# A layer kernel with attention and eight experts: the routing of part 0 at one operation per step over four sequences, its sends two sequences later, bias shifts and logits two per step

## Chip, cores and metric

One core of a Trainium2 chip. The metric is the device time of one execution in microseconds.

## The reference

A gated recurrent layer, then a transformer layer with two of eight experts per token, over 32 sequences of 256 tokens of 128 numbers:

```python
x = x + recurrent(layernorm(x))            # associative scan in logs, DIM_INNER = 192
z = layernorm(x)
# the layer that is added: x <- x + layer(z)
h = layernorm(z) * g1 + b1
q, k, v = h @ Wq, h @ Wk, h @ Wv           # 16 heads of 8
attn = softmax(q k^T / sqrt(8)); z = z + (attn v) @ Wo
m = layernorm(z) * g2 + b2
probs = softmax(m @ Wg); wts, idx = top_k(probs, 2); wts /= sum(wts)
h1 = gelu(einsum('td,edf->etf', m, W1) + b1); ye = einsum('etf,efd->etd', h1, W2) + b2
out = x + z + sum over the two chosen experts of wts * ye
```

All 8,192 tokens are routed: each goes to two experts, in rows of a table in memory (`expert_in`) that is ordered by expert in blocks of 256 rows.

## The kernel before

The program is written by hand, engine by engine: each engine has its own list of instructions and waits for semaphores of the others. Stages in order of time: the recurrent layer (to about 130 us), layer norm and q, k, v (to about 204), attention over 32 sequences (to about 710), the expert stage in blocks of 256 rows (to about 990), the sum of the two expert outputs.

Attention runs over sequences b = 0 to 31 in 16 steps each (one head per step, c = 0 to 15; step t = 16b + c). In a step PE does both halves of two score products (`scores`): the transposed ones of step t, which ScalarE turns into exponentials (`exp_step`, two PSUM banks), and plain ones 26 steps ahead, whose row maxima DVE takes (`max_chunk`, three PSUM banks). Every four steps PE multiplies by the values (`pv`). The rest of the work hangs on named steps: transposes, normalization and output projection of the sequence before (`ctx_t`, `ctx_norm`, `ctx_n`, `ctx_o`, `ctx_add`), transposes of the maxima (`max_t`), which ScalarE copies out (`max_evac`) and SP writes into the next sequence's operand.

Into the same steps go pieces of the expert stage. Sequences 2 to 9 each have a bias shift for one expert (`b1_shift`, four matmuls of one column, added by DVE in `b1_add`); POOL's `split_weight` waits for it, and what POOL does in the same turn of its loop is queued behind: in turns 6, 10, ... the second layer norm of eight tiles (`moments5`, `normed5`), in the next turn `hi5` and `lo5`. PE transposes the normed tiles (`tp5_group`, c = 13), ScalarE copies them (`mt_evac`), and in sequences 7, 8, 11, 12, ..., 31, 32 PE computes router logits (`logits`, four tiles of eight columns), which DVE copies out (`read_logits`).

The tokens are routed in two parts of 16 sequences. Part 0 has its logits by sequence 20 (`ROUTE0`). `route(0)` on DVE is a generator of 37 operations in a fixed order: 16 of them (two choices, one-hot codes, running counts), then, after two matmuls on PE (`counts`), 21 more (starts of the experts' rows, row numbers `idx`, table of blocks `blke`, weights). Two are taken per step. When `idx` is there, POOL sends each of 32 tiles to its two rows, 64 indirect DMAs (`scatter`), each at a step of attention (`scatter_step`) and in the order of POOL's loop. SP starts to load expert blocks when all logits are done and part 0's sends have landed. Part 1 is routed after attention.

Of the kernel before, what the change touches and what calls it, by code (L numbers as in the profile page):

```python
# [16 lines left out]
NB, SL = 32, 256  # L17
# [46 lines left out]
def layer_kernel(nc, x, w_hg, b_hg, w_out, b_out, h0, g1, be1, g2, be2, wq, wk, wv, wo, wg, w1, b1,  # L64
# [8 lines left out]
    with ctx:  # L73
# [417 lines left out]
        def _(pool):  # L491
# [199 lines left out]
            def scatter_step(i):  # L691
                first = 16 * (ROUTE0 + 2) + 4
                return first + i * (16 * NB - 4 - first) // (2 * HN)
# [3 lines left out]
            def scatter_due(before):  # L697
                i = sent[0]
                if i < 2 * HN and scatter_step(i) < before:
                    if i == 0:  # L700
                        pool.wait_ge(mh_ready, OCT0[1])
                        pool.wait_ge(idx_ready, 1)
                    pool.wait_ge(st_done, scatter_step(i) + 1)
                    scatter(i // 2, i % 2)
                    sent[0] += 1
                    return True
                return False
# [22 lines left out]

            pool.wait_ge(norm_last, 1)
            nc.gpsimd.tensor_tensor(rr[1][:, 0, :], vv[1][:, 0, :], mhalf[:, 0, :], ALU.pow).then_inc(rs_last, 1)
            lo5(LAST)
            pool.wait_ge(mh_ready, NO)
# [27 lines left out]
        def _(act):  # L762
# [126 lines left out]
            for b in range(NB + 1):  # L889
                for c in range(16):  # L890
                    if b < NB:
                        exp_step(16 * b + c)
                    if c == 0 and group_at(b - 7) is not None:
                        mt_evac(group_at(b - 7))
                    if c == 2 and b == ROUTE0 + 1:
                        exp_gate(0)
                    if b > 0 and c == 3:
                        ctx_evac(b - 1)
                    if b + 1 < NB and c == 8:
                        max_evac(b + 1)  # L900
                    if b > 0 and c == 10:
                        cnt_evac(b - 1)
# [39 lines left out]
        def _(dve):  # L942
# [304 lines left out]
            for b in range(NB + 1):  # L1247
                for c in range(16):
# [4 lines left out]
                    if c == 4 and 2 <= b < 2 + NE:  # L1253
                        b1_add(b - 2)
                    if c == 5 and group_at(b - 7) is not None:
                        read_logits(group_at(b - 7))
                    if b == ROUTE0 and 6 <= c < 14 or b == ROUTE0 + 1 and c >= 6:
                        next(first_route, None)
                        next(first_route, None)
                    if b == ROUTE0 + 1 and c == 5:  # L1260
                        next(first_route)
# [74 lines left out]
        def _(pe):  # L1336
# [167 lines left out]
            def b1_shift(k):  # L1504
                pe.wait_ge(wst_in[k % 2], 16 * (k // 2 + 1))
                pe.wait_ge(x3_ready, k + 1)
                for c in range(FC):
                    last = mm(bank[7][:, 256 + FC * k + c:256 + FC * k + c + 1], wst[k % 2][:, P * c:P * c + P],
                              aff[:, 3:4])
                last.then_inc(b1_done, 1)  # L1510
# [30 lines left out]
            def logits(k, dst, mt):  # L1541
                pe.wait_ge(mt_ready, k + 1)
                for t in range(4):
                    last = mm(dst[:, NE * t:NE * t + NE], mt[:, P * t:P * t + P], wgs[:, :])
                last.then_inc(lg_done, 1)
# [14 lines left out]
            for t in range(16 * NB + 16):  # L1560
# [5 lines left out]
                if c == 3 and 2 <= b < 2 + NE:  # L1566
                    b1_shift(b - 2)
                if c == 3 and group_at(b - 7) is not None:
                    pe.wait_ge(x3_ready, b - 1)
                    pe.wait_ge(lg_read, group_at(b - 7))  # L1570
                    logits(group_at(b - 7), bank[7][:, 288:288 + 4 * NE], MT)
                if c == 3 and b == ROUTE0 + 1:
# [6 lines left out]
                if b + 1 < NB and c == 7:  # L1579
# [4 lines left out]
                    if b == ROUTE0 + 1:  # L1584
# [139 lines left out]
```

## Time and profile before

| | us |
|---|---|
| median of 3 runs | 1090.25 (1088.21 to 1096.7) |
| the profiled execution | 1088.48, its span 1086.7 |
| mean granted TensorE clock | 0.868 |
| PE busy, DVE busy | 805.1, 807.1 |
| ScalarE busy, POOL busy | 582.9, 529.5 |

Busy times are for the whole span, over stages with different limits. The granted clock is a share of 2.4 GHz; its two levels are 1.00 and 0.50, and a number between is a mean over a stretch that had both. A duration is that of one instruction; what an engine waited for stands in brackets behind it.

### The profile page before, as it was taken

How to read it: one execution, taken by the hardware profiler on the slowest of the kernel's cores; microseconds unless marked ns; L12 is line 12 of the kernel's file. 1: busy time of each engine (PE TensorE's matmuls, PEld its weight loads, DVE VectorE, ACT ScalarE, POOL GpSimd, SP SyncE). 2: the span in 40 equal slices, each digit the busy share in tenths (PEclk: the TensorE clock that was granted, in tenths of full speed). 3: DMA queues.
4: the chain of work that ended last, by engine and by line, in shares of the span. 5: the costliest groups of instructions: out<-in, count | busy, mean ns of one | idle time of the engine just before them, and what ended most of it. 6: DMA issues, size and time to landing. Idle time of an engine off the chain costs nothing.

```text
span 1086.7 us, 25396 instructions
## 1 busy us (share of the span) xinstructions
PE 805.1 (74%) x8366; PEld 486.2 (45%) x8367; DVE 807.1 (74%) x1600; ACT 582.9 (54%) x1198; POOL 529.5 (49%) x669
## 2 busy tenths in 40 slices
PE   3587566788989888887888687848888999994000
PEld 2355444334444444443333333436777888874000
DVE  7788689788767988889858675056888888888521
ACT  6754278467656777776457567324444554542000
POOL 9500099302252726150365847317676146665774
PEclk9999789789888999998679979558999999998555
DMA  7820024211111122111011210004444444443422
GB/s 182 317 78 1 1 88 159 108 51 50 50 40 37 56 60 60 31 32 31 18 41 57 64 43 24 23 20 94 114 111 116 95 111 123 126 123 103 121 76 64
DMA packets 132074, 84.19 MB, mean 77 GB/s; under 512 B 54521, under 2 KB 117629, under 8 KB 131983
## 3 DMA queue, kind: packets, MB, share of 16 engines
q1 hardware_dynamic: 123790, 66.20, 21.3%
q0 software_dynamic: 8192, 16.79, 5.7%
q8 instruction: 55, 0.90, 0.3%
q14 instruction: 37, 0.30, 0.1%
HBM read 30.25 MB, written 41.94 MB: 66 GB/s over the span
## 4 chain that ended last, share of the span: by engine, by line
PE 56%; DVE 11%; issue 10%; POOL 9%; ACT 8%; another core or an unknown queue 1%; DMA 1%; ACTq 0%; POOLq 0%; DVEq 0%
PE bank L1338 53%; ACT arena L854 5%; POOL HT L756 3%; POOL Z L756 3%; DVE arena L1101 2%; DVE arena L1037 2%; PE bank L1518 2%; PE bank L1342 1%; POOL rr L496 1%; DVE QK L1294 1%; POOL xh L500 1%; DVE mom L956 1%; DVE Z L1021 1%; ACT arena L764 1%
## 5 line engine op out<-in xcount | busy, mean ns | idle before, releaser
L1101 DVE TENSOR_REDUCE arena<-bank 128x2 f32<-128x512 f32 x512 | 330.0, 685 | 86.3 <-PE bank L1338 73.3
L854 ACT ACTIVATE arena<-bank 128x512 f32<-128x512 f32 x512 | 286.1, 594 | 160.2 <-PE bank L1338 144.2
L1338 PE MATMUL bank<-QK 32*128 32x256 f16 (+1 forms) x2048 | 185.6, 295 | 68.4 <-ACT arena L854 42.7
L1338 PE MATMUL bank<-w2p,QK 128*128 x1280 | 220.5, 247 | 1.4 <-DVE arena L1301 1.4
L929 ACT ACTIVATE arena<-bank,b1s 128x256 f32<-128x256 f32 x320 | 125.2, 475 | 129.2 <-PE bank L1338 96.2
L688 POOL DMA_INDIRECT expert_in<-HT,idx x128 | 133.7, 1044 | 99.3 <-PE bank L1338 57.3
L1338 PE MATMUL bank<-arena,w1h 128*128 128x256 f16 x640 | 168.3, 279 | 10.8 <-issue 5.2
L1338 PE MATMUL bank<-arena,VA 128*32 128x256 f32 x2048 | 154.3, 424 | 0.7 <-ACT arena L854 0.7
L1338 PEld LDWEIGHTS bank<-QK 32*128 32x128 f16 (+1 forms) x2048 | 52.3, 94 | 203.8 <-ACT arena L854 151.3
L1338 PEld LDWEIGHTS bank<-w2p,QK 128*128 128x128 f16 x1280 | 124.8, 98 | 11.6 <-issue 1.7
L1296 DVE TENSOR_TENSOR QK<-arena,QK 128x1024 f16<-128x1024 f32 x80 | 100.4, 1256 | 2.7
L756 POOL DMA_INDIRECT Z<-expert_out,idx x64 | 65.6, 1025 | 67.5 <-DMA expert_out<-arena 37.2
L1338 PE MATMUL bank<-arena,w1l 128*128 128x256 f16 x320 | 88.8, 278 | 11.9 <-issue 11.3
L1294 DVE CAST QK<-arena 128x1024 f16<-128x1024 f32 x80 | 63.7, 796 | 32.3 <-ACT arena L929 31.5
L1338 PEld LDWEIGHTS bank<-arena,VA 128*32 128x32 f32 x2048 | 57.0, 117 | 59.5 <-issue 32.7
L756 POOL DMA_INDIRECT HT<-expert_out,idx x64 | 67.9, 1061 | 28.8 <-issue 18.9
L496 POOL TENSOR_TENSOR rr<-vv,mhalf 128x8 f32<-128x8 f32 (+1 forms) x16 | 36.3, 2271 | 91.0 <-DVE vv L973 90.7
L1342 PE MATMUL bank<-cst,xh 128*128 128x128 f32 x192 | 39.4, 348 | 53.3 <-POOL xh L500 30.1
L607 POOL COPY VA<-HT 128x128 f32<-128x128 f32 x64 | 16.8, 293 | 118.2 <-PE bank L1338 118.1
L1338 PEld LDWEIGHTS bank<-arena,w1h 128*128 x640 | 63.3, 99 | 23.7 <-issue 14.9
L1338 PE MATMUL bank<-arena 64*128 64x128 f32 (+2 forms) x672 | 66.5, 299 | 9.4 <-DVE arena L1060 9.3
L1301 DVE TENSOR_REDUCE arena<-bank 128x256 f32<-128x512 f32 x80 | 54.8, 685 | 11.9 <-PE bank L1338 7.5
(158 smaller groups left out, 1146.7 us busy)
## 6 DMA issues: line engine op xcount, KB each, us to landing
QK<-qk_parts SPq DMA_DIRECT2D x96, 128.0 KB
expert_in<-arena SPq DMA_DIRECT2D x40, 256.0 KB, 3.3
expert_out<-arena SPq DMA_DIRECT2D x80, 128.0 KB
qk_parts<-arena SPq DMA_DIRECT2D x16, 512.0 KB, 2.8
X<-x SPq DMA_DIRECT2D x8, 512.0 KB, 5.9
wst<-w SPq DMA_DIRECT2D x16, 256.0 KB, 2.8
out<-arena SPq DMA_DIRECT2D x16, 256.0 KB
expert_in<-HT,idx POOLq DMA_INDIRECT x128
```

What stands on the lines that cost most here:

```text
L496: nc.gpsimd.tensor_tensor(rr[j % 2][:, 0:n, :], vv[j % 2][:, 0:n, :], mhalf[:, 0:n, :], ALU.pow)\
L688: pool.indirect_dma_start(xs, bass.IndirectOffsetOnAxis(idx[:, k, n:n + 1], 0), MHL[:, n, :], None).then_inc(scattered[n // HN], 16)
L756: pool.indirect_dma_start(gat[k][:, n, :], None, ys[0:BS * BLK0[part + 1], :], bass.IndirectOffsetOnAxis(idx[:, k, n:n + 1], 0))\
L854: nc.scalar.activation(PT[t % 8], bank[3 + t % 2][:, :], ACT.Exp, scale=DH ** -0.5)\
L929: last = nc.scalar.activation(G32[s][:, BS * c:BS * c + BS], bank[2 + 2 * s + c // 2][:, BS * (c % 2):BS * (c % 2) + BS], ACT.Gelu_apprx_t ...
L1037: V.tensor_tensor_scan(ot[j % 2][:, c, t], ag[s][:, t], zg[s][:, t], h0g[:, c:c + 1], ALU.mult, ALU.add).then_inc(scan_done, 1)
L1101: V.tensor_reduce(nmax[n % 2][:, :, 4 * j + g], bank[u % 3][:, :].rearrange("p (q t) -> p q t", q=2), AX.X, ALU.max, negate=True).then_inc ...
L1294: V.tensor_copy(GH[q], G32[q % 2]).then_inc(gh_own, 1)
L1296: V.tensor_tensor(GL[q], G32[q % 2], GH[q], ALU.subtract).then_inc(gl_ready, 1)
L1301: V.tensor_reduce(YB[s], bank[6 + s][:, :].rearrange("p (h k d) -> p h d k", h=2, k=2), AX.X, ALU.add) .then_inc(yb_ready, 1)
L1338: return nc.tensor.matmul(dst, lhsT, rhs, start=start, stop=stop)
L1342: last = nc.tensor.transpose(bk[:, P * t:P * t + P], src[:, t0 + t, :], ident)
```

## The change

Four things move; no operation is added or taken away. Routing of part 0 takes one operation per step: 16 in steps 6 of sequence 20 to 5 of sequence 21, then, with `counts` and the exponential of part 0 one sequence later, 21 from step 5 of sequence 22. The sends begin at step 384 (sequence 24) instead of 356, every 2.4 steps; those left at the end go out before and after POOL's last power (`rs_last`) and after the last `lo5`. The bias shift's four matmuls go two each into steps 0 and 1, before all four in step 3. The logits' four tiles go two each into steps 3 and 4, before all in step 3. Reads of them, the transposes of the maxima and their copy move by one step, and `b1_add` waits for the logits where a sequence has both.

```diff
@@ POOL
             def scatter_step(i):
-                first = 16 * (ROUTE0 + 2) + 4
-                return first + i * (16 * NB - 4 - first) // (2 * HN)
+                return 16 * (ROUTE0 + 4) + i * 12 // 5
...
-                    pool.wait_ge(st_done, scatter_step(i) + 1)
+                    pool.wait_ge(st_done, min(scatter_step(i), 16 * NB - 1) + 1)
...
+            for _ in range(5):
+                scatter_due(32 * NB)
             pool.wait_ge(norm_last, 1)
             nc.gpsimd.tensor_tensor(rr[1][:, 0, :], vv[1][:, 0, :], mhalf[:, 0, :], ALU.pow).then_inc(rs_last, 1)
+            for _ in range(4):
+                scatter_due(32 * NB)
             lo5(LAST)
+            while scatter_due(32 * NB):
+                pass
@@ ScalarE
-                    if c == 2 and b == ROUTE0 + 1:
+                    if c == 2 and b == ROUTE0 + 2:
                         exp_gate(0)
...
-                    if b + 1 < NB and c == 8:
+                    if b + 1 < NB and c == 9:
                         max_evac(b + 1)
@@ DVE
-                    if c == 4 and 2 <= b < 2 + NE:
+                    if c == 5 and 2 <= b < 2 + NE:
+                        if group_at(b - 7) is not None:
+                            dve.wait_ge(lg_done, group_at(b - 7) + 1)
                         b1_add(b - 2)
-                    if c == 5 and group_at(b - 7) is not None:
+                    if c == 6 and group_at(b - 7) is not None:
                         read_logits(group_at(b - 7))
-                    if b == ROUTE0 and 6 <= c < 14 or b == ROUTE0 + 1 and c >= 6:
+                    if 16 * ROUTE0 + 6 <= 16 * b + c < 16 * ROUTE0 + 22 or 16 * ROUTE0 + 37 <= 16 * b + c < 16 * NB:
                         next(first_route, None)
-                        next(first_route, None)
-                    if b == ROUTE0 + 1 and c == 5:
-                        next(first_route)
@@ PE
-            def b1_shift(k):
-                pe.wait_ge(wst_in[k % 2], 16 * (k // 2 + 1))
-                pe.wait_ge(x3_ready, k + 1)
-                for c in range(FC):
+            def b1_shift(k, half):
+                if half == 0:
+                    pe.wait_ge(wst_in[k % 2], 16 * (k // 2 + 1))
+                    pe.wait_ge(x3_ready, k + 1)
+                for c in range(FC // 2 * half, FC // 2 * half + FC // 2):
...
-                if c == 3 and 2 <= b < 2 + NE:
-                    b1_shift(b - 2)
-                if c == 3 and group_at(b - 7) is not None:
+                if c < 2 and 2 <= b < 2 + NE:
+                    b1_shift(b - 2, c)
+                if c in (3, 4) and group_at(b - 7) is not None:
                     pe.wait_ge(x3_ready, b - 1)
                     pe.wait_ge(lg_read, group_at(b - 7))
-                    logits(group_at(b - 7), bank[7][:, 288:288 + 4 * NE], MT)
-                if c == 3 and b == ROUTE0 + 1:
+                    logits(group_at(b - 7), bank[7][:, 288:288 + 4 * NE], MT, range(2 * c - 6, 2 * c - 4))
+                if c == 3 and b == ROUTE0 + 2:
                     pe.wait_ge(x3_ready, b - 1)
                     counts(0, bank[7][:, 320:320 + 2 * NE])
...
-                if b + 1 < NB and c == 7:
+                if b + 1 < NB and c == 8:
...
-                    if b == ROUTE0 + 1:
+                    if b == ROUTE0 + 2:
                         pe.wait_ge(cnt_read, 1)
                     max_t(b + 1)
```

## Rows read from the trace of the kernel before

**Rows 1.** The page: busy times, and granted TensorE clock in 40 slices of 27.2 us.
```profile
PE 805.1 (74%) x8366; PEld 486.2 (45%) x8367; DVE 807.1 (74%) x1600; ACT 582.9 (54%) x1198; POOL 529.5 (49%) x669
...
PEclk9999789789888999998679979558999999998555
```
**Rows 2.** Windows, sequences 16, 19, 20 to 23: us, five engines' busy, PEclk, DMA, GB/s.
```profile
454.10:466.60 12.50, 10.73 (x150) 4.59 (x144) 12.30 (x28) 9.73 (x20) 3.66 (x11) 1.00 0.11 34
...
479.10:492.30 13.20, 12.21 (x158) 6.00 (x154) 11.13 (x21) 10.51 (x20) 2.83 (x3) 1.00 0.11 32
...
492.30:512.10 19.80, 15.47 (x178) 6.74 (x174) 17.77 (x37) 11.96 (x23) 0.52 (x2) 0.86 0.07 21
512.10:532.10 20.00, 16.04 (x146) 6.61 (x146) 17.51 (x45) 10.37 (x21) 3.66 (x11) 0.67 0.08 23
532.10:548.20 16.10, 13.80 (x122) 5.44 (x122) 11.94 (x24) 8.69 (x17) 9.74 (x13) 0.63 0.11 29
548.20:569.00 20.80, 16.90 (x157) 7.38 (x154) 11.42 (x21) 10.63 (x20) 11.62 (x13) 0.67 0.18 52
```
**Rows 3.** Timeline of DVE in sequences 20 and 21: start, us, instruction.
```profile
499.93 0.41 DVE L1169 TENSOR_REDUCE arena<-arena 128x32 f32<-128x256 f32 x1
...
501.56 0.68 DVE L1101 TENSOR_REDUCE arena<-bank 128x2 f32<-128x512 f32 x1
502.16 0.41 DVE L1173 TENSOR_TENSOR arena<-arena,cst 128x256 f32<-128x256 f32 x1
...
511.64 0.42 DVE L1191 TENSOR_TENSOR arena<-arena 128x256 f32<-128x256 f32 x1
...
520.04 0.16 DVE L1195 COPY arena<-bank 128x16 f32<-128x16 f32 x1
...
534.28 0.19 DVE L1239 TENSOR_TENSOR wts<-arena,wts 128x32 f32<-128x32 f32 x1
```
**Rows 4.** Timeline of PE: a bias shift, a seam, logits.
```profile
260.71 1.05 PE L1338 MATMUL bank<-aff,wst 128*128 128x1 f32 x8
...
471.22 0.39 PE L1338 MATMUL bank<-QK 32*128 32x256 f16 x4 [0.67 <-ACT arena L854]
...
483.40 1.06 PE L1338 MATMUL bank<-wgs,arena 128*128 128x8 f32 x8
```
**Rows 5.** Windows, sequences 3, 5, 7 and 8, all with bias shifts.
```profile
256.90:269.60 12.70, 11.61 (x158) 5.56 (x150) 11.06 (x21) 9.79 (x20) 2.92 (x5) 1.00 0.19 54
...
283.70:299.20 15.50, 14.32 (x158) 6.47 (x154) 12.68 (x29) 9.84 (x20) 2.92 (x5) 0.78 0.16 44
...
312.00:334.00 22.00, 19.22 (x170) 9.86 (x170) 11.54 (x22) 10.52 (x20) 11.32 (x16) 0.69 0.11 32
334.00:351.00 17.00, 15.80 (x170) 8.01 (x170) 11.47 (x23) 10.70 (x21) 5.23 (x6) 0.80 0.14 40
```
**Rows 6.** Timeline of POOL and PE in sequence 6: split, normed tiles, their transposes.
```profile
304.31 0.69 POOL L621 TENSOR_SCALAR wst<-wst,aff 128x512 f32<-128x512 f32 x1 [12.13 <-PE bank L1338]
...
310.60 6.22 POOL L669 TENSOR_SCALAR xh<-Z,mean,rr 128x128 f32<-128x128 f32 x8
...
313.78 0.66 PE L1342 MATMUL bank<-cst,xh 128*128 128x128 f32 x4 [2.58 <-POOL xh L669]
```
**Rows 7.** Waits from 495 to 705 (total, times, longest); ScalarE and POOL timelines.
```profile
ACT arena L854 <- remote: 14.0, 5, 3.8
...
557.90 1.08 ACT L854 ACTIVATE arena<-bank 128x512 f32<-128x512 f32 x2 [2.52 <-remote]
...
622.35 0.95 POOL L688 DMA_INDIRECT expert_in<-HT,idx  x1 [0.30 <-issue]
```
**Rows 8.** Timeline of POOL and SP after the last step of attention.
```profile
711.55 1.67 POOL L732 TENSOR_TENSOR rr<-vv,mhalf 128x8 f32<-128x8 f32 x1 [19.55 <-DVE vv L973]
...
719.03 2.12 POOL L680 TENSOR_TENSOR HT<-xh,HT 128x1024 f16<-128x1024 f32 x1 [5.81 <-ACT HT L764]
720.82 21.39 SPq L467 DMA_TRANSPOSE arena<-expert_in  x8
```

More of the change, by code:

```diff
@@ L1502, in max_t @@
                 last.then_inc(nmt_done, 1)
-            def b1_shift(k):
-                pe.wait_ge(wst_in[k % 2], 16 * (k // 2 + 1))
-                pe.wait_ge(x3_ready, k + 1)
-                for c in range(FC):
+            def b1_shift(k, half):
[3 more added lines that the diff above has]
+                for c in range(FC // 2 * half, FC // 2 * half + FC // 2):
                     last = mm(bank[7][:, 256 + FC * k + c:256 + FC * k + c + 1], wst[k % 2][:, P * c:P * c + P],
                               aff[:, 3:4])
-                last.then_inc(b1_done, 1)
+                if half == 1:
+                    last.then_inc(b1_done, 1)
             def ctx_t(b):
@@ L1539, in tp5_group, with logits @@
                 transposes(bank[6], xh[j % 2], 4 * g).then_inc(tp5, 1)
-            def logits(k, dst, mt):
-                pe.wait_ge(mt_ready, k + 1)
-                for t in range(4):
+            def logits(k, dst, mt, tiles=range(4)):
+                if tiles[0] == 0:
+                    pe.wait_ge(mt_ready, k + 1)
+                for t in tiles:
                     last = mm(dst[:, NE * t:NE * t + NE], mt[:, P * t:P * t + P], wgs[:, :])
-                last.then_inc(lg_done, 1)
+                if tiles[-1] == 3:
+                    last.then_inc(lg_done, 1)
             def counts(part, dst):
```

## The prediction

> **What bounds the kernel now.** I read the page first. No engine is busy over three quarters of the span, and the row of granted TensorE clock is not flat: in slices 19 to 21 (489 to 570 us) it falls to 8, 6 and 7 tenths [rows 1]. So I cut the attention loop into its sequences, from one `ctx_add` to the next, with the view of windows. A sequence without extra work takes 12.5 us, one with logits 13.2 us, both at full clock (1.00 is the 2.4 GHz level, 0.50 the 1.2 GHz one). The four in which the routing of part 0 runs and its first sends go out take 19.8, 20.0, 16.1 and 20.8 us [rows 2]. Undisturbed they would be 13.2 + 12.5 + 12.5 + 13.2 = 51.4; they are 76.7, so 25.3 us are lost there. That is where the change works.
>
> Why they are long: the timeline of DVE shows it. A `max_chunk` holds DVE 0.60 us to the next start (501.56 to 502.16), and two routing operations follow in each step; from 499.93 to 512.10 stand 16 operations, 7 chunks and one `ctx_norm` (0.73), so the 16 cost 12.17 - 4.2 - 0.73 = 7.2 us [rows 3]. A step then takes 1.5 us where PE wants 12.5/16 = 0.78. PE waits for the score banks that DVE has yet to read, and its granted clock falls to the lower level while it so waits: 0.86, 0.67, 0.63, 0.67 in the four rows [rows 2]. Low time is twice the missing clock times the length: 5.5 + 13.2 + 11.9 + 13.7 = 44 us.
>
> What low time costs is read before the routing, where DVE isn't the limit: a sequence with a bias shift is 12.70 us at 1.00 and 15.50 us at 0.78, that is 2.8 us for 6.8 us of low time, 0.41 us per us [rows 5]. In a sequence that is low all through, x = 12.5 + 0.41x, x = 21.2 us, 1.33 us per step. That is longer than what DVE needs with one operation, so low time and DVE's lateness cover each other.
>
> **The change part by part.**
>
> *Routing, one operation per step.* No operation is removed: 16 run in the 16 steps from step 6 of sequence 20, the other 21 in 21 steps from step 5 of sequence 22. First stretch: 16 chunks x 0.60 + 7.2 + one `ctx_norm` 0.73, one `ctx_add` 0.34, six statistics at about 0.2 (DVE is busy 12.30 us in a sequence with eight of them, 11.13 in one without) [rows 2] = 19.1 us of DVE against 12.5 us of PE: 6.6 us late. Second stretch: most operations are small; from 520.04 to 534.67 stand 10 chunks, 2 statistics, a norm, an add and 0.7 us of idle beside the 21, which leaves about 6.5 us for them [rows 3]. 21 x 0.60 + 6.5 + two norms 1.46 + 0.34 + 0.1 = 21.0 us against 21 x 0.78 + 0.65 for the logits = 17.0: 4.0 us late. Together 10.6 us if nothing is absorbed. Three score banks let PE run up to two steps ahead, 1.5 us in each stretch, so the lower end is 7.6. To this comes low time. With L us low, the four sequences go from 62.0 us (L = 0) to 4 x 21.2 = 84.8 (all low, DVE covered), in proportion 62.0 + 0.27 L. (For the routing of before, whose 7.2 + 6.5 us of operations I count as late, the same way gives 44 + 24.7 at full clock for the other 1.92 sequences + 0.48 x 13.7 + 2.5 for a freeze = 77.8; it is 76.7.) The step is now 1.05 us with an operation, not 1.5, so PE waits 0.27 instead of 0.7 us per step. I take L = 15, a third of before, near the small end, since in regular sequences PE waits 0.67 us for ScalarE at a seam and stays at 1.00 [rows 2, 4]. Sum for the four: 66.0 us, 10.7 less than now; bounds 51.4 + 7.6 = 59.0 (17.7 less) and 84.8 (8.1 more).
>
> *Sends two sequences later.* 64 sends at 2.4 steps each as before (2.375), from step 384 instead of 356. POOL sends about 6.7 per sequence in both. After `normed5` (6.2 us for eight tiles) it is behind and sends back to back, 0.96 us each with 0.30 between. In such runs, and only there, all engines freeze: ACT's `exp` waited five times, 14.0 us in all, for a source the trace can't name, the longest 3.8 us, right after the send at 622.35 [rows 7]. The first of these five (2.5 us, at 558) lies in the fourth of the four sequences and belongs to the sends that move away; the other four hang on octets 5 and 6, which stay. What is new is the end: sends 53 to 63 fall due at or after the last step. Eight go out back to back, 8 x 1.26 = 10 us from 700, where POOL now idles 19.55 us until the last power at 711.55; three go between that and `lo5`, 3.8 us into 5.81 us of idle [rows 8]. So as issue time they cost nothing; if the attention ended 1.5 us sooner against them, the power would be late by so much. The last lands about 720, and SP starts the expert loads, which wait for it, at 720.82 for another reason, the last logits. What they can cost is a freeze on the chain that sets the end: 0 to 7.6 us (twice the longest), I take one mean freeze, 14.0/5 = 2.8 us.
>
> The Trainium skill ("Runtime: NRT & Kernel Launch", Instruction fetch mechanics) says that each sequencer fetches its instructions by its own DMA queue in blocks of 16 KiB, mostly hidden. By "hidden" alone the tail's 2.8 us would be 0; that the freezes are late fetches no run here shows.
>
> *Bias shifts, two per step at steps 0 and 1.* POOL's `split_weight` waits for them (12.13 us idle until 304.31), and in sequence 6 the statistics of octet 0 are queued behind it; `xh` comes at 310.60, and PE stands 2.58 us for it [rows 6]. After that wait PE's clock falls: sequence 7 takes 22.0 us at 0.69, sequence 8 17.0 at 0.80 [rows 5]. Now the shift ends some 2.2 us earlier in the sequence (two steps and the half), so the wait falls to about 0.5: I count 2.0 us. The low time behind it, 13.6 + 6.8 = 20.4 us or 8.4 us of price, may go or stay, as sequences 7 and 8 keep shifts and logits with their narrow matmuls, only spread; I count half, 4.2 us (bounds 0 and 8.4). Sequence 5's own fall (2.8 us) I leave: it may come in any sequence with a shift, or in none; bounds 2.8 less to 5 more. The eight instructions take 1.05 us of PE, and half of them now fills the 0.67 us wait after step 0 [rows 4]; a sequence with shifts costs 0.2 us over one without, so this is at most 8 x 0.2 = 1.6 us.
>
> *Logits, two tiles per step at steps 3 and 4.* 1.06 us of PE in both [rows 4]. Steps 4 and 5 no longer pair, which adds about 0.2 in each of 14 sequences; the maxima's transposes, one step later, let steps 7 and 8 pair, which gives back 0.1 to 0.2 in all. Bounds: 9 less (14 x the 0.65 that logits cost now) and 3 more; nearest to the rows is zero for shifts and logits together, and I take zero. The new wait of DVE at step 5 for the logits holds only `b1_add` of sequences 7 and 8; chunk 5 is behind those matmuls on PE anyway, so it is free. Were it not, the chunks behind it would hold PE's score banks.
>
> **Sum**, from the profiled execution's own 1088.5 us (span 1086.7): 1088.5 - 10.7 + 2.8 - 2.0 - 4.2 = 1074.4, so 1074 us. The median of the runs shown, 1090.25, is 1.8 above that execution; about 1% (11 us) is what a measurement can tell from no change.
>
> **The rivals.**
>
> *The clock falls as before* (chance 0.25). Routing still makes PE wait in every step, and 44 us stay low: 62.0 + 0.27 x 44 = 73.9, only 2.8 less than now; 1088.5 - 2.8 + 2.8 - 6.2 = 1082 us. For it: the first stretch still has DVE 6.6 us late. Against: PE's wait per step is under half.
>
> *It falls through all four* (0.12), the one that ends slower. Place: step 6 of sequence 20 to the end of 23; price 84.8 - 76.7 = 8.1 us; it decides from 67 us of low time on, where 62.0 + 0.27 x 67 = 80.1 is over 76.7 by the 3.4 us that the early gain (6.2) has over the tail's freeze (2.8). With 2.8 and -6.2 as in the sum, 1093 us, without the early gain 1099. For it: low time follows PE's waits, and these now last four sequences. Against: in the second stretch small operations cost DVE only 0.2 us a step. The Trainium skill ("TensorE: Matmul & The Clock Gate", A second HAM failure mode) tells of a kernel whose frequent short idles between groups of matmuls made the gate swing; the trace agrees at two operations per step, and by that page spreading would lengthen the swing.
>
> *Full clock in all four and after octet 0* (0.08): 1088.5 - 17.7 + 2.8 - 2.0 - 8.4 = 1063 us.
>
> *The change doesn't do what it says at the end* (0.05): two freezes in the tail, 7.6 instead of 2.8, on an otherwise right sum: 1079 us.
>
> *The forecast*, 1066 to 1082 us, has 0.50.
>
> **How the numbers follow.** The range 1062 to 1091 takes in the forecast, the first and the last rival, and the third where it is over 1062; it leaves out the rival that ends slower and the lower half of the third, together 0.16. Faster by over 1%, under 1079, is 0.45 of the forecast's 0.50, the 0.08 of full clock and 0.02 of the tail's rival, 0.55. Slower, over 1101, is half of the second rival, 0.06, where neither the early gain comes nor the tail's freeze stays single. Within 1% is the other 0.39.
>
> **What would show it.** Sequences 20 to 23 should take about 16, 16, 14.5 and 16 us with granted clock above 0.85; DVE's steps there should show one chunk and one operation, 1.05 us. No freeze in 23; sends at 700 to 710 and POOL's last power still at the end of the last statistics. PE's wait for octet 0 should be under 1 us and sequence 7 under 18 us. The prediction is wrong if the clock in 20 to 23 stays below 0.75, if the power waits behind sends, or if sequences with logits or shifts take over 13.5 us at full clock.

## The result and the profile after

The changed kernel takes 1065.85 us in the median of 10 runs (1062.19 to 1067.49), the kernel before 1097.35 us over the 10 runs beside it (1088.21 to 1107.11). The ratio is 0.9711, 95% interval 0.9674 to 0.9748: faster by 2.9%. The forecast of 1074 us had the direction and its range holds the result, but it is 8 us too long: the median lies just below the band of 1066 to 1082 us to which the forecast gave half its chance, and two of its terms are far from what they measure.

The profiled execution of the changed kernel takes 1060.18 us (span 1058.4, mean granted clock 0.89). That of before, against which the sum was made, took 1088.48, one of the shortest of its kernel; so the traces differ by 28.3 us where the medians differ by 31.5.

The page after the change answers to [rows 1]. A slice is 26.5 us now, and the three from 476 to 556 us, in which routing runs, read 9, 9 and 8 tenths where they read 8, 6 and 7.

```profile
PE 792.3 (75%) x8366; PEld 483.4 (46%) x8367; DVE 806.3 (76%) x1600; ACT 583.7 (55%) x1198; POOL 529.0 (50%) x669
...
PEclk9999889969999999999989697569999999998555
```

Windows of the kernel before, from one `ctx_add` to another (sequences 2 to 19, sequences 24 to 32), not shown ahead; columns as in [rows 2]:

```profile
244.10:492.30 248.20, 223.17 (x2708) 105.61 (x2700) 206.11 (x390) 181.23 (x349) 101.32 (x156) 0.94 0.16 46
569.00:708.30 139.30, 112.30 (x1186) 51.10 (x1182) 78.68 (x153) 84.11 (x160) 80.43 (x105) 0.85 0.14 41
```

The same after the change, with sequences 5, 7, 8, 20 to 23 and 27 by themselves. They answer to [rows 2, 5]:

```profile
246.70:478.70 232.00, 210.61 (x2708) 100.89 (x2700) 205.89 (x390) 181.39 (x349) 101.35 (x156) 1.00 0.17 49
...
284.90:297.60 12.70, 11.56 (x158) 5.61 (x150) 12.40 (x29) 9.83 (x20) 2.92 (x5) 1.00 0.18 54
310.30:324.40 14.10, 13.80 (x169) 7.22 (x166) 11.56 (x23) 10.52 (x20) 9.11 (x13) 1.00 0.16 49
324.40:338.00 13.60, 13.20 (x168) 6.99 (x170) 11.38 (x23) 10.70 (x21) 5.23 (x6) 1.00 0.17 50
478.70:495.20 16.50, 13.99 (x178) 6.54 (x174) 14.70 (x30) 11.96 (x22) 0.52 (x2) 1.00 0.10 25
495.20:511.00 15.80, 12.79 (x130) 5.24 (x130) 15.56 (x35) 9.15 (x18) 3.50 (x11) 0.78 0.10 27
511.00:526.30 15.30, 13.15 (x174) 6.03 (x166) 14.32 (x29) 10.58 (x21) 9.98 (x13) 1.00 0.10 29
526.30:544.00 17.70, 15.82 (x146) 7.43 (x142) 14.87 (x33) 10.31 (x20) 0.52 (x2) 0.71 0.08 24
544.00:680.10 136.10, 114.97 (x1182) 52.06 (x1174) 78.81 (x154) 84.28 (x160) 87.46 (x112) 0.82 0.15 45
585.30:605.10 19.80, 17.77 (x146) 8.00 (x138) 11.66 (x22) 10.64 (x20) 13.62 (x16) 0.62 0.19 58
```

So the 28.3 us of span went: 16.2 in sequences 2 to 19, which now hold full clock throughout; 11.5 in 20 to 23 (76.7 to 65.2); 3.2 in 24 to 32; and 2.6 were given back ahead of the first `ctx_add` (244.13 to 246.74), where no edit lies. After the last `ctx_add` nothing changed (378.4 and 378.3 us). That last stretch is not as steady as this pair makes it look: in the kernels below with the tail of one of these two it takes 380.8 to 386.3 us, so some us of any difference between two single executions can lie there.

Timelines of PE, DVE, POOL and SP after the change: transposes of octet 0, the first eight tiles that are normed together (the answer to [rows 6]), two steps of routing ([rows 3]), two integer operations of routing with what POOL does beside them, and the tail ([rows 8]):

```profile
309.87 0.66 PE L1346 MATMUL bank<-cst,xh 128*128 128x128 f32 x4 [0.34 <-POOL xh L669]
...
490.95 0.69 DVE L1106 TENSOR_REDUCE arena<-bank 128x2 f32<-128x512 f32 x1
491.56 0.41 DVE L1182 TENSOR_TENSOR arena<-arena 128x256 f32<-128x256 f32 x1
492.00 0.69 DVE L1106 TENSOR_REDUCE arena<-bank 128x2 f32<-128x512 f32 x1
...
517.89 1.10 DVE L1203 TENSOR_SCALAR cntn<-arena 128x8 int32<-128x8 f32 x1
520.35 0.85 DVE L1205 TENSOR_SCALAR cntn<-cntn 128x8 int32<-128x8 int32 x1
...
517.92 1.04 POOL L676 CAST HT<-xh 128x1024 f16<-128x1024 f32 x1
519.05 2.13 POOL L680 TENSOR_TENSOR HT<-xh,HT 128x1024 f16<-128x1024 f32 x1
...
683.31 1.67 POOL L733 TENSOR_TENSOR rr<-vv,mhalf 128x8 f32<-128x8 f32 x1 [1.96 <-DVE vv L978]
690.80 2.12 POOL L680 TENSOR_TENSOR HT<-xh,HT 128x1024 f16<-128x1024 f32 x1 [2.05 <-ACT HT L769]
...
692.58 5.24 SPq L467 DMA_TRANSPOSE arena<-expert_in  x4
```

PE's wait for octet 0 fell from 2.58 to 0.34 us. A routing step takes 1.05 us. In the tail POOL still waits for DVE's last statistics (1.96 us, before 19.55) and again ahead of `lo5` (2.05 us, before 5.81): the late sends fit into its idle time.

The waits from 478 to 716 us answer to [rows 7], where ACT had waited 14.0 us in five freezes, waits whose source the profile gives only as `remote`:

```profile
ACT arena L859 <- remote: 1.2, 2, 0.9
```

One sign that the prediction named against itself did show: sequences 7 and 8, which hold both shifts and logits, take 14.0 and 13.6 us at full clock, over its 13.5.

### The profile page after: what moved, and what is told of

The parts are those of the page before. It is cut to its first block, busy times and chain, and to the rows that moved or that the text cites. A ratio compares the mean times of both kernels' runs of the same rounds, so it can differ in the third digit from the quotient of the medians.

```text
span 1058.4 us, 25424 instructions
## 1 busy us (share of the span) xinstructions
PE 792.3 (75%) x8366; PEld 483.4 (46%) x8367; DVE 806.3 (76%) x1600; ACT 583.7 (55%) x1198; POOL 529.0 (50%) x669
## 4 chain that ended last, share of the span: by engine, by line
PE 57%; issue 11%; POOL 10%; DVE 10%; ACT 8%; DMA 1%; ACTq 0%; another core or an unknown queue 0%; POOLq 0%; DVEq 0%
PE bank L1342 52%; ACT arena L859 4%; POOL Z L761 3%; POOL HT L761 3%; PE bank L1524 2%; DVE arena L1042 2%; POOL xh L500 2%; POOL rr L496 2%; PE bank L1346 1%; ACT arena L769 1%; DVE QK L1298 1%; PE bank L1531 1%; DVE arena L1106 1%; ACT arena L934 1%; DVE Z L1026 1%
## 5 line engine op out<-in xcount | busy, mean ns | idle before, releaser
L1342 PE MATMUL bank<-QK 32*128 32x256 f16 (+1 forms) x2048 | 181.4, 286 | 54.1 <-ACT arena L859 32.4
L1342 PE MATMUL bank<-arena,VA 128*32 128x256 f32 x2048 | 149.3, 413 | 0.7 <-ACT arena L859 0.7
L1342 PEld LDWEIGHTS bank<-w2p,QK 128*128 128x128 f16 x1280 | 124.3, 98 | 13.2 <-issue 3.7
L1342 PE MATMUL bank<-arena,w1l 128*128 128x256 f16 x320 | 88.4, 276 | 12.7 <-issue 12.5
L1298 DVE CAST QK<-arena 128x1024 f16<-128x1024 f32 x80 | 62.5, 782 | 31.8 <-ACT arena L934 29.4
L1342 PEld LDWEIGHTS bank<-arena,w1h 128*128 x640 | 63.0, 99 | 22.9 <-issue 14.6
L1305 DVE TENSOR_REDUCE arena<-bank 128x256 f32<-128x512 f32 x80 | 54.8, 685 | 13.5 <-PE bank L1342 7.7
```

The costliest lines, as they stand in the source:

```text
L1298: V.tensor_copy(GH[q], G32[q % 2]).then_inc(gh_own, 1)
L1305: V.tensor_reduce(YB[s], bank[6 + s][:, :].rearrange("p (h k d) -> p h d k", h=2, k=2), AX.X, ALU.add) .then_inc(yb_ready, 1)
L1342: return nc.tensor.matmul(dst, lhsT, rhs, start=start, stop=stop)
```

## The experiments

The theory: three causes act each in its own stretch, the early pieces (through POOL's wait in sequence 6), the routing's density and the sends. The rivals: one cause, such as the bursts of narrow matmuls or the way the stage ahead of the loop ends, is behind the rest. All lengths here are differences of the starts of `ctx_add` in DVE's timeline, in each kernel's one profiled execution; ratios are to the runs of before on the same chip.

```
kernel                median   ratio (95%)              first    seqs   seqs    seqs    seqs
                       us                               ctx_add  2-8    2-19    20-23   24-32
before                   -                              244.13   106.9  248.2   76.7    139.3
after                 1065.85  0.9711 (0.9674-0.9748)   246.74    91.3  232.0   65.2    136.1
e1 early pieces       1076.35  0.9797 (0.9728-0.9866)   246.52    91.3  233.3   75.3    139.2
e2 routing and sends  1079.45  0.9818 (0.9726-0.9909)   244.53   106.8  248.2   63.3    139.4
e3 POOL's order       1093.51  0.9944 (0.9899-0.9990)   252.79    96.2  237.6   76.4    139.0
e4 half rate          1064.88  0.9697 (0.9623-0.9770)   246.45    91.2  232.0   63.1    136.0
e5 shift at step 0    1085.52  0.9858 (0.9787-0.9929)   246.46    89.0  231.3   76.8    139.4
e6 shift in halves    1104.70  1.0065 (1.0022-1.0108)   252.14   109.3  250.7   76.8    140.0
e7 logits, maxima     1093.17  0.9926 (0.9890-0.9962)   248.10   100.9  241.9   75.1    138.8
e8 sends late         1096.17  0.9955 (0.9911-0.9999)   249.27   104.4  249.9   69.1    140.4
e9 after, shift whole 1066.47  0.9726 (0.9678-0.9774)   243.92    89.8  230.3   63.2    138.8
e10 three edits       1064.14  0.9700 (0.9660-0.9739)   245.92    88.5  229.0   61.7    137.4
e11 sends after loop  1123.42  1.0236 (1.0166-1.0305)   247.92    91.3  232.1   65.2    121.2
e12 paced sends       1057.04  0.9602 (0.9554-0.9650)   246.45    91.3  231.8   61.3    140.2
```

**e1 and e2: the change in two.** e1 has the shifts, the logits and the maxima of the change, with routing and sends as before; e2 the reverse.

```diff
# e1: undone from the change
-                return 16 * (ROUTE0 + 4) + i * 12 // 5
+                first = 16 * (ROUTE0 + 2) + 4
+                return first + i * (16 * NB - 4 - first) // (2 * HN)
...
-                    if 16 * ROUTE0 + 6 <= 16 * b + c < 16 * ROUTE0 + 22 or 16 * ROUTE0 + 37 <= 16 * b + c < 16 * NB:
+                    if b == ROUTE0 and 6 <= c < 14 or b == ROUTE0 + 1 and c >= 6:
+                        next(first_route, None)
                         next(first_route, None)
# e2: undone from the change
-                if c < 2 and 2 <= b < 2 + NE:
-                    b1_shift(b - 2, c)
-                if c in (3, 4) and group_at(b - 7) is not None:
+                if c == 3 and 2 <= b < 2 + NE:
+                    b1_shift(b - 2)
+                if c == 3 and group_at(b - 7) is not None:
```

> Only the bias shifts, logits and the transposes of the maxima move; routing and sends stay as before. Two independent gains (my theory): sequences 2 to 19 take about 232 us instead of 248 with the granted clock at 1.00 in all of them, the four routing sequences still 75 to 78 us; ratio to before 0.980 to 0.987. Rival, the early gain was the luck of one execution and the routing carries the change: clock falls again in two or three of sequences 2 to 9, 245 us or more, ratio 0.995 to 1.005.

> Only routing and sends change; shifts, logits and maxima stay at their old steps. My theory: the four routing sequences take 64 to 68 us instead of 76.7, sequences 2 to 19 lose 10 to 18 us to the lower clock as before, ratio 0.986 to 0.993. Rival, routing is the whole lever: ratio 0.975 or less. Rival, routing gains nothing without the new steps of the rest: four sequences over 74 us, ratio above 0.997.

Windows of e1 (first two) and e2, sequences 2 to 19 and 20 to 23:

```profile
246.50:479.80 233.30, 212.06 (x2708) 101.22 (x2699) 206.25 (x390) 181.49 (x349) 101.44 (x156) 0.99 0.17 49
479.80:555.10 75.30, 60.58 (x600) 25.98 (x596) 58.91 (x124) 41.65 (x79) 25.57 (x38) 0.77 0.11 32
...
244.50:492.70 248.20, 223.20 (x2708) 105.77 (x2700) 206.22 (x391) 181.20 (x349) 101.31 (x156) 0.94 0.16 46
492.70:556.00 63.30, 55.09 (x602) 24.46 (x604) 58.62 (x125) 41.38 (x80) 14.94 (x27) 0.84 0.10 27
```

Both gave at least what was expected, 2.0% and 1.8%, and both intervals lie below 1 and reach into the ranges expected. In the traces each part acts almost wholly in its own stretch: e1 takes 14.9 us out of sequences 2 to 19 (with one fall of the clock, in 12) and 1.4 out of 20 to 23, e2 takes nothing out of the first and 13.4 out of the second. The intervals of the ratios are too wide to say whether the parts add up exactly.

**e3: POOL's wait.** The kernel before, where in turn 6 the second norm goes ahead of the split:

```diff
-                if b - 2 < 2 * NE:
+                if b - 2 < 2 * NE and b != 6:
                     split_weight(b - 2)
...
                     normed5(j, 1)
+                if b == 6:
+                    split_weight(b - 2)
```

> The kernel before with one change: in turn 6 of POOL's loop the second layer norm of octet 0 runs ahead of the weight split that waits for the bias shift, so PE no longer stands 2.58 us for it. If that wait makes the clock fall behind it (what I predicted), sequences 7 and 8 take 28 to 33 us instead of 39 and the ratio is 0.991 to 0.996. If the narrow matmuls in step 3 make it fall (rival), the wait goes but sequences 7 and 8 still show a clock under 0.85 each and 36 us or more; ratio 0.997 to 1.001.

Windows of e3, sequences 7 and 8:

```profile
316.60:332.10 15.50, 14.60 (x166) 7.22 (x162) 11.44 (x23) 10.53 (x20) 6.01 (x7) 0.89 0.15 45
332.10:349.00 16.90, 15.90 (x168) 8.31 (x170) 11.38 (x22) 10.67 (x21) 5.24 (x6) 0.80 0.14 40
```

Sequence 7 falls from 22.0 to 15.5 us, sequence 8 stays at 16.9 [rows 5]. So the fall in 7 hangs in good part on the wait and the fall in 8 does not. Sequences 4 and 5 had no fall here either, though their shifts are untouched; the loop's start was 8.7 us later. So of the 10.7 us that sequences 2 to 8 are shorter, 4.0 are not the wait's doing.

**e5 and e6: place or halves.** Both are the kernel before with the shifts alone changed; e5 keeps the four matmuls together and moves them, e6 leaves them in place and halves them.

```diff
# e5
-                if c == 3 and 2 <= b < 2 + NE:
+                if c == 0 and 2 <= b < 2 + NE:
                     b1_shift(b - 2)
# e6 (b1_shift in halves as in the change, b1_add at c == 5)
-                if c == 3 and 2 <= b < 2 + NE:
-                    b1_shift(b - 2)
+                if c in (3, 4) and 2 <= b < 2 + NE:
+                    b1_shift(b - 2, c - 3)
```

> The kernel before with one edit: each sequence's four shift matmuls stay together but stand at step 0 of the sequence instead of step 3. POOL's split_weight waits for them, so POOL's turn of sequence 6 ends some 3 us earlier. Theory of the wait: PE's wait for octet 0 in sequence 6 falls from 2.58 us to under 1 us, sequence 7 falls from 22.05 to about 15.4 us as in the run where POOL's order was changed, and the ratio is 0.991 to 0.996. Rival (the halving is what counts): the wait is shorter, but sequences 4 and 5 keep 14.1 and 15.5 us and sequence 7 stays above 18 us; ratio 0.996 to 1.000.

> The kernel before with one edit: the four shift matmuls two each at steps 3 and 4, the add of the bias at step 5. Theory of the burst: the falls of the clock in sequences 4 and 5 (14.12 and 15.51 us) come from four narrow matmuls in one step; both fall to 12.7 us, sequence 7 stays above 20 us, because octet 0 comes as late as before; ratio 0.995 to 0.998. Rival (those falls depend on how the stage ahead of the loop ended, since they were absent with whole shifts where that stage ended 8.7 us later): the two sequences follow the first context add, 12.7 us each where it comes at 246 us or later, 14 to 15.5 us where it comes at 244 us, and the ratio is 0.999 to 1.002.

Windows of e5, sequences 2, 7 and 8:

```profile
246.50:259.00 12.50, 11.49 (x156) 5.57 (x150) 11.20 (x22) 9.74 (x20) 2.93 (x5) 1.00 0.20 56
...
309.10:322.30 13.20, 12.97 (x164) 6.96 (x162) 11.22 (x23) 10.52 (x20) 8.70 (x12) 1.00 0.17 53
322.30:335.40 13.10, 12.78 (x168) 6.80 (x170) 11.14 (x22) 10.65 (x21) 5.25 (x6) 1.00 0.18 52
```

Windows of e6, sequences 2, 5 and 7:

```profile
252.10:265.10 13.00, 11.99 (x158) 5.75 (x154) 11.31 (x21) 9.86 (x20) 2.93 (x5) 1.00 0.20 54
291.10:307.10 16.00, 14.80 (x158) 6.74 (x152) 12.92 (x30) 10.00 (x20) 2.93 (x5) 0.79 0.16 44
...
321.60:344.10 22.50, 21.07 (x170) 10.25 (x170) 11.62 (x22) 10.64 (x20) 9.99 (x14) 0.62 0.11 31
```

So the early gain lies in the place, not in the halves. At step 0 the whole shift costs nothing (12.5 us, as long as a sequence without one), no fall is left in sequences 2 to 10, and 2 to 19 take 231.3 us, less than in the changed kernel, with one fall in 11 (14.5 us). Halves in the old place cost more (13.0 against 12.7 us), leave falls in four sequences (5, 6, 7 and 8; before 4, 5, 7 and 8), and the kernel is slower than before by 0.65% (0.22 to 1.08). So both theories of e6 fell: not the burst, and not the loop's start alone, which at 252.14 still had falls in 5 and 6. Over all kernels: with the shift at steps 0 or 0 and 1 (after, e1, e4, e5, e9 to e12) none has a fall in sequences 2 to 6; with it at step 3 (before, e2, e3, e6, e7, e8) five of six have two or three there, in changing sequences, and all six are long in 7 and 8. The place is not all of it: with the whole shift at step 0 and the logits in halves, sequence 7 still fell in e9 (14.8 us) and e12 (16.2 us at 0.79), not in e10, and single falls in 11, 12 or 15 (e1, e5, e8) stand where no shift is.

**e7: logits and maxima alone.** The kernel before with these pieces of the change; readout, add of the bias and copy of the maxima move a step later with them.

```diff
-                if c == 3 and group_at(b - 7) is not None:
+                if c in (3, 4) and group_at(b - 7) is not None:
...
-                    logits(group_at(b - 7), bank[7][:, 288:288 + 4 * NE], MT)
+                    logits(group_at(b - 7), bank[7][:, 288:288 + 4 * NE], MT, range(2 * c - 6, 2 * c - 4))
...
-                if b + 1 < NB and c == 7:
+                if b + 1 < NB and c == 8:
```

> The kernel before with one edit: the four logits matmuls two each at steps 3 and 4, with the readout and the row of maxima a step later as in the change. Theory: the wait for octet 0 stays at 2.6 us and sequence 7 above 18 us; sequence 8 falls from 16.94 to about 13.6 us; logits sequences of later octets cost 0.08 us more each and plain ones 0.17 us less; ratio 0.996 to 0.999. Rival (the logits bursts make the fall in sequence 7): sequences 7 and 8 both fall to about 14 us; ratio 0.988 to 0.992.

Windows of e7, sequences 7 and 8:

```profile
314.90:332.10 17.20, 16.40 (x168) 8.08 (x166) 11.65 (x22) 10.66 (x20) 9.04 (x13) 0.80 0.13 40
332.10:349.00 16.90, 16.00 (x170) 7.67 (x170) 11.61 (x22) 10.89 (x21) 5.23 (x6) 0.80 0.14 40
```

A miss: sequence 8 stays long, so the logits' halves do not mend it either; and PE waited not 2.6 but 0.28 us for octet 0 here, because falls in 5 and 6 (13.9 and 15.2 us) had delayed PE itself, and 7 and 8 fell all the same, 7 to 17.2 us. Plain sequences took 12.35 instead of 12.52 us and logits sequences 13.25 instead of 13.17, as expected. The whole gains 0.7%, more than expected.

**e8: the sends alone.** The kernel before with the change's `scatter_step` and its order of sends in the tail; the routing stays at two per step.

```diff
-                first = 16 * (ROUTE0 + 2) + 4
-                return first + i * (16 * NB - 4 - first) // (2 * HN)
+                return 16 * (ROUTE0 + 4) + i * 12 // 5
```

> The kernel before with one edit: the sends of part 0 start two sequences later and run into the tail, as in the change; the routing stays two operations per step in sequences 20 and 21. Theory: sequences 20 and 21 stay at about 19.8 and 20.0 us; sequences 22 and 23, which hold no routing operation in this order, lose what the sends cost there, from 16.1 and 20.8 to about 15 and 16 us, and the rest of the loop is longer or shorter by no more than 3 us; ratio 0.994 to 0.998. Rival (the low clock of 22 and 23 is what routing left behind): all four sequences stay within 1 us, ratio 0.999 to 1.003. Second rival (the late sends hurt the tail): the loop's last sequences and the stretch after the last context add grow by over 3 us, ratio above 1.001.

Windows of e8, sequences 20 to 23:

```profile
499.20:519.00 19.80, 15.44 (x176) 6.74 (x174) 17.76 (x38) 12.02 (x23) 0.53 (x2) 0.86 0.07 21
519.00:538.90 19.90, 16.08 (x146) 6.61 (x146) 17.40 (x44) 10.28 (x21) 8.60 (x17) 0.67 0.08 23
538.90:555.10 16.20, 13.88 (x122) 5.43 (x122) 12.00 (x25) 8.76 (x17) 5.47 (x7) 0.62 0.09 26
555.10:568.30 13.20, 12.20 (x156) 5.99 (x154) 11.13 (x22) 10.52 (x20) 0.53 (x2) 1.00 0.10 32
```

Sequences 20 to 22 are those of [rows 2] to 0.1 us, so the two sends that stood in 22 cost nothing there, where about 1 us was expected, and the rival of a low clock left behind by the routing fits 22; sequence 23 falls from 20.8 to 13.2 at full clock. So of the 13.4 us that e2 takes out of the four, the sends' leaving is 7.6 and the spreading of routing, undone last, 5.8 (69.1 to 63.3).

**e11: no sends in the loop.** The changed kernel, all sends held back to the loop's last step and the tail.

```diff
-                return 16 * (ROUTE0 + 4) + i * 12 // 5
+                return 16 * NB + 2
```

> The changed kernel with all sends of part 0 held back until the last step of attention, so that they run one after another in the tail: 64 x 1.26 = 81 us of POOL there, of which about 25 us is idle now, so the whole is some 40 to 60 us longer. What counts is sequences 24 to 31. Theory (sends make the long sequences): 26 to 28 and 31, now 15.6, 19.8, 14.3 and 21.2 us, fall to 13 to 14 us each, some 17 us less in all, and no engine waits for an unnamed source. Rival (octets 5 and 6 make them long by their own work): they stay within 1 us each.

Windows of e11, sequences 26, 27, 30 and 31:

```profile
570.50:582.90 12.40, 10.70 (x146) 4.67 (x138) 11.03 (x21) 9.63 (x19) 10.04 (x13) 1.00 0.12 34
582.90:598.90 16.00, 15.20 (x156) 7.13 (x154) 11.54 (x22) 10.55 (x20) 0.53 (x2) 0.79 0.09 27
624.50:635.60 11.10, 9.42 (x120) 3.97 (x108) 6.08 (x12) 8.52 (x18) 9.99 (x13) 1.00 0.01 2
635.60:653.10 17.50, 15.99 (x120) 7.05 (x120) 1.40 (x4) 10.89 (x20) 0.00 (x0) 0.70 0.01 1
```

The sends cost sequences 24 to 32 14.9 us. Of that 13.3 lie in the four that norm an octet or transpose it (26, 27, 30, 31: 70.3 to 57.0, for 34 sends) and 1.6 in four others (24, 25, 28, 29: 52.6 to 51.0, for 19 sends). No wait for an unnamed source is left between 478 and 666 us, so the freezes in the loop come with the sends. Sequences 27 and 31 stay at 16.0 and 17.5 us below full clock, for another reason than the sends; 26 to 28 and 31 lose 11.8 us of the 17 that were expected. In the tail the sends cost far more: the stretch after the last `ctx_add` is 77.3 us longer (455.6 against 378.3), the span 63.6.

The sends alone do not make a freeze, though. POOL's timeline in e11 has its 64 sends in one run, the first and the last of them here:

```profile
658.58 1.25 POOL L688 DMA_INDIRECT expert_in<-HT,idx  x1 [23.89 <-PE bank L1342]
...
738.58 0.96 POOL L688 DMA_INDIRECT expert_in<-HT,idx  x1 [0.30 <-issue]
```

After the second each starts 1.26 to 1.27 us behind the one before, and POOL is held up nowhere, while the other engines have little to do; in the loop before the change POOL itself stood 1.1 to 1.5 us in three of the five freezes. What else a freeze needs is open.

**e4, e9, e10: a better routing and shift.** e4 is the changed kernel with the first 16 operations in every second step. e9 is the changed kernel with the whole shift at step 0 (as in e5). e10 has both, and the two integer operations three steps later. The new line shown is e10's; e4's ends in `16 * ROUTE0 + 37 <= 16 * b + c < 16 * NB` as in the change, without the three steps left free:

```diff
-                    if 16 * ROUTE0 + 6 <= 16 * b + c < 16 * ROUTE0 + 22 or 16 * ROUTE0 + 37 <= 16 * b + c < 16 * NB:
+                    if 16 * ROUTE0 + 6 <= 16 * b + c < 16 * ROUTE0 + 37 and c % 2 == 0 or 16 * b + c == 16 * ROUTE0 + 37 or 16 * ROUTE0 + 41 <= 16 * b + c < 16 * NB:
```

> The changed kernel, with the first 16 routing operations in every second step (from step 6 of sequence 20 to step 4 of sequence 22) instead of every step. If DVE being late is what is left there (my theory), PE waits less and keeps its clock: sequences 20 and 21 take 14 to 15 us each instead of 16.4 and 15.9, the four 60 to 63 us instead of 65.3; ratio to before 0.966 to 0.970, 2 to 4 us under the changed kernel. Rival, any routing in the loop costs its own duration: the four stay at 65 us and ratio 0.971.

> The changed kernel with one edit: the four shift matmuls whole at step 0 instead of two each at steps 0 and 1. Theory (earliness is what pays, halving costs): sequences with a shift fall from 12.71 to 12.4 to 12.5 us, octet 0 comes as early as in the changed kernel, sequences 7 and 8 stay at 13 to 14 us with full clock, first to last context add of sequences 2 to 19 takes 229 to 231 us instead of 232.0; ratio to before 0.967 to 0.971. Rival (halving is what keeps the clock up): falls return in at least one of sequences 4 to 8, 2 to 10 us in all; ratio 0.973 to 0.980.

> The changed kernel with three edits: the shift whole at step 0, routing's first 16 operations one in every second step, and routing's two integer operations on the block counts three steps later, behind POOL's cast and difference of octet 3. Theory: the two integer operations take 0.2 us each instead of 1.10 and 0.85, sequences 20 to 23 take 61 to 63.5 us instead of 65.2, and with the shift the whole is 3 to 6 us shorter than the changed kernel; ratio to before 0.964 to 0.969. Rival (the two operations are slow for another reason, or the clock falls elsewhere for it): sequences 20 to 23 stay at 64 to 66 us, ratio 0.969 to 0.973.

Timeline of DVE in e10, the two integer operations:

```profile
517.07 0.16 DVE L1203 TENSOR_SCALAR cntn<-arena 128x8 int32<-128x8 f32 x1
517.87 0.16 DVE L1205 TENSOR_SCALAR cntn<-cntn 128x8 int32<-128x8 int32 x1
```

Each edit does in the trace what it was to do: shift sequences take 12.35 instead of 12.71 us, the two operations 0.16 us each instead of 1.10 and 0.85, and sequences 20 to 23 take 61.7 instead of 65.2. That is 6.5 us in these two stretches, but 1.3 of it goes back in 24 to 32 and 5.3 after the last `ctx_add` (383.6 against 378.3 us), and the 3 to 6 us that were expected of the whole did not come: the medians, 1064.88, 1066.47 and 1064.14, can't be told from the changed kernel's. Alone, e4 takes sequences 20 and 21 to 14.6 and 15.5 us and the four to 63.1, just over the 60 to 63 expected. In e9 a fall in sequence 7 (14.8 us at 0.88) gave a part back.

**e12: paced sends.** e10 with nine sends due in each of 24, 25, 28 and 29, three to six in the others, and 16 after the last step:

```diff
+            paced = [16 * (ROUTE0 + 4 + s) + 16 * i // n
+                     for s, n in enumerate((9, 9, 3, 4, 9, 9, 4, 6)) for i in range(n)]
...
-                return 16 * (ROUTE0 + 4) + i * 12 // 5
+                return paced[i] if i < len(paced) else 16 * NB + 2 * (i - len(paced))
```

> The kernel of e10 with the in-loop sends paced: nine in each of sequences 24, 25, 28 and 29, where no octet is normed, and three to six in each of 26, 27, 30 and 31; as many as before stay for the tail. Theory (a send costs where it meets an octet's work, next to nothing in a plain sequence: with and without sends, sequence 25 differs by 0.3 us and sequence 27 by 3.8): 26, 27, 30 and 31, now 15.7, 19.9, 13.8 and 21.4 us, lose 4 to 8 us in all, the plain four gain under 2 us, and the ratio to before is 0.963 to 0.968. Rival (a send costs the same 0.3 us wherever it stands, or a dense run of sends costs more): the eight sequences stay within 2 us in all, ratio 0.969 to 0.974.

Windows of e10 (first) and of e12, sequences 24 to 31:

```profile
536.60:660.80 124.20, 103.86 (x1111) 46.30 (x1108) 77.59 (x150) 80.36 (x153) 80.94 (x105) 0.86 0.15 45
```

```profile
539.50:666.40 126.90, 104.77 (x1111) 46.29 (x1108) 77.37 (x149) 79.83 (x153) 79.79 (x104) 0.83 0.15 44
```

Waits of e12 from 478 to 676 us:

```profile
ACT arena L862 <- remote: 10.5, 4, 3.7
```

It is the fastest of all, 1057.04 us in the median of 7 runs, and the interval of its ratio, taken on another chip than e10's, ends just below those of the changed kernel and of e10. But its profiled execution is the slowest of the seven (1064.16) and does not show why: the eight sequences take 126.9 instead of 124.2 us there, with four freezes. Nor did the edit place the sends as it says: each still waits its turn in POOL's loop, and 9, 3, 9 and 4 went out in sequences 24, 25, 28 and 29 (7, 2, 7 and 3 in e10) and 27 instead of 34 in the four with an octet. Those four lost 1.6 us (70.8 to 69.2), not 4 to 8, and the other four grew by 4.3 (53.4 to 57.7), not by under 2. The gain is measured; that it comes from sparing the octets' sequences is not shown.

## Why the prediction was right, and where it failed

**Routing, one operation per step: the sum right, its parts not.** Forecast for sequences 20 to 23: 66.0 us in the sum, while the 16, 16, 14.5 and 16 named as signs make only 62.5, with the clock above 0.85. Measured: 16.4, 15.9, 15.3 and 17.7, together 65.2 at 0.87, in steps of 1.05 us. The low time, from the clocks of the windows of 21 and 23, is some 17 us where 15 was taken. The two rivals in which the clock falls as before, or through all four, fell with that. The Trainium skill ("TensorE: Matmul & The Clock Gate", A second HAM failure mode) tells of a kernel whose frequent short idles made the gate oscillate, and the prediction read from it that spreading would lengthen the swing. That did not come: the clock over the four is 0.71 before and 0.87 after, and with the late sends in both 0.78 for the dense routing (e8) and 0.84 for the spread one (e2). What the working had wrong is whose loss it was: it gave all but one freeze of 2.5 us to routing, and e8 shows that the sends' leaving gives back 7.6 in sequence 23 alone. The share of routing was too large and that of the sends too small; that the two cancelled was luck.

**Sends: the tail's cost was not there.** The step "one mean freeze, 2.8 us" failed: ACT's rows have none between the last step and 716 us, and sequences 24 to 32 were 3.2 shorter instead. "The other four hang on octets 5 and 6, which stay" failed in this execution (1.2 us are left in ACT's rows), though the back-to-back sends stayed; the freezes are 5.9 us in e4, 5.8 in e9, 4.5 in e10, 10.5 in e12. In the loop they come with the sends (e11), but how long they are changes from one execution to the next, so a mean of five was no price. Their length is not what they cost either: the four octet sequences, which held 11.5 us of them before and 1.2 after, took 69.9 us before and 70.3 after. The 3.2 us lie outside those (most in 28, 16.5 to 14.3), and they are not shown to be the sends' doing, as e2 and e8 with the same late sends take 139.4 and 140.4 us. That POOL's power would not wait behind sends was right.

**Shifts and octet 0: right in kind, much too small.** Forecast 2.0 + 4.2 = 6.2 us; measured 16.2. The wait itself fell by 2.24, near what was counted. "I count half" of the low time in 7 and 8 was the failing step: sequences 7 and 8 gave 11.3 us together, all of what the working had as its bound (2.0 + 8.4) and more. The price of 0.41 per us of low time came from a sequence without logits; in sequence 8, e3's 16.9 us at 0.80 against 13.2 in e5, less the 0.2 that a shift at step 3 costs by itself, make an estimate of 3.5 for 6.8 of low time, about 0.5. The second was "sequence 5's own fall I leave": 4 and 5 lost theirs too, 4.2 us. The other 0.7 lies in the plain sequences, less what the logits cost. The mechanism named for it, the wait, explains only part: e3 took the wait away and left 8 at 16.9 us, e7 and e8 had hardly a wait there (0.28 and 0.14 us) and were long. What parts the kernels with two to five falls in sequences 2 to 8 from those with one or none is the place of the shift in the sequence (e5). Why four narrow matmuls at step 3 go with falls of the clock and at step 0 mostly do not is open.

**Effect of shifts and logits on PE taken as zero: right over the whole, not in 7 and 8.** Shift sequences gain 0.04 us (12.75 to 12.71), logits sequences lose 0.08, plain ones gain 0.17. The bound of 0.2 us per shift sequence is what a whole shift at step 0 gives (e5, 0.23); the halving gives it away. Where both meet, in 7 and 8, the spread pieces take 14.0 and 13.6 us at full clock against 13.2 each in e5, some 1.3 us that the term left out and that tripped the prediction's own sign of 13.5.

**Sum.** Against 1074.4 the profiled execution is 14.2 shorter: 10.0 from the early term, 6.0 from the stretch of the late sends (+2.8 forecast, -3.2 measured, and that not shown to be theirs), 0.8 from routing, less 2.6 given back ahead of the loop. The rival of full clock, 1063 us, comes nearer to the median than the forecast, with an early term of 10.4 that was still too small and 17.7 us of routing that were not reached.

## What to carry to other kernels

Price each piece of extra work by the step in which it stands: the same four matmuls were free at one step, cost 0.24 us at another, and went there with falls of the clock in two to five of the seven sequences 2 to 8; try the place before splitting the piece. A transfer that "hides" behind other engines can still slow them: read what a sequence costs with and without it, and keep it away from the sequences with the most else to do. Count what a stretch takes, not what its longest waits add up to. When two parts of a change meet in one stretch, undo them one by one, or the sum can be right for wrong reasons.

## What the runs showed of the hardware

Two integer operations of DVE on eight elements took 1.10 and 0.85 us instead of 0.16: the first starts with POOL's cast (517.89 and 517.92) and ends with it (518.99 and 518.96), the second ends with POOL's difference (521.20 and 521.18), and moved off them they are short again (e10). The Trainium skill ("SBUF — State Buffer", Who interferes with whom) has it that a `tensor_scalar` of DVE can take the pair of ports that it shares with GpSimd, and that whichever of the two issues first keeps the pair for its whole instruction while the other is blocked; the two ends agree with that, and in the second case POOL had begun first (519.05 against 520.35). It cost 1.6 us of DVE.

Sends from POOL, 0.96 us each in a run, made four sequences with an octet's work 13.3 us longer (34 sends) and four others 1.6 (19 sends), by the difference of e11. A run of 64 of them beside nearly idle engines showed no freeze. In before, e2, e3, e5, e6 and e8, whose work up to the first `ctx_add` is the same, that came between 244.13 and 252.79 us; what sets it is open.
